# A first feed-forward layer that scales its hidden activations by expert shares and sums in PSUM

## The chip, the core and the metric

The kernel runs on one core of a Trainium2 chip. TensorE (PE in the rows; PEld is its loading of weights) multiplies matrices into the eight banks of PSUM, VectorE (DVE), ScalarE (ACT) and GpSimd (POOL) do the element-wise work, and SyncE (SP) issues transfers. Each engine works through its own instructions in order and waits on semaphores where it needs another's result. The metric is the device time of one execution in microseconds.

## The reference

Input x has 32 sequences of 64 tokens of width 128 (2048 tokens), with a context of the same shape. Two layers follow one another, each with a cross-attention and a feed-forward part on a normed input, added to x:

```python
x = x + _L0_xattn_ref(_layernorm(x), ctx, ...)   # Fourier transforms and quaternion products
x = x + _L0_ffn_ref(_layernorm(x), ...)
x = x + _L1_xattn_ref(_layernorm(x), ctx, ctx, mask, ...)   # 16 heads of width 8
x = x + _L1_ffn_ref(_layernorm(x), ...)
# _L0_ffn_ref: 8 experts and a shared one, hidden width 128
shared = silu(x @ sh_up_w + sh_up_b) @ sh_down_w + sh_down_b
comb = top-2 shares of softmax(x @ gate_w.T), zero for the other experts
h = silu(einsum('nd,edh->neh', x, up_w) + up_b)
ye = einsum('neh,ehd->ned', h, down_w) + down_b
y = einsum('ned,ne->nd', ye, comb) + shared
```

Every expert is computed for every token in this first feed-forward; the share of an expert that a token did not choose is zero.

## The kernel before

The 2048 tokens are 16 tiles of 128, in four groups of four tiles. X holds the running sum, tokens on partitions; xT holds normed tokens turned round, features on partitions. The program runs through stages: the first attention with its transforms (to about 80 us), the first feed-forward (to 194), the second attention (to 288), routing (to 330), and the second feed-forward by gathered expert tiles. Every engine has its instructions written out by hand in one order, and semaphore counts join the orders; no scheduler changes them.

The first feed-forward is 36 units, one for an expert (or the shared one, ORDER puts it first) and a group of four tiles. `unit_of` runs through two halves of the tokens, and in a half through the experts with two groups each. For unit i PE forms the hidden activations of 512 tokens (up-projection, 128 by 512, into `up_b`), ACT applies SiLU with the bias and writes `hid` (two buffers), and PE makes four down-projections (`go_down`) of 128 tokens each into `down_b`, tokens on partitions. DVE's `add_expert` then adds each tile to X, times the token's share `comb` of that expert: four instructions of 128 columns (L856). `go_down` waits until the add of two units before is done. The output biases are a separate sum: `turn_shares` transposes the shares by a product with the identity, ACT copies them to `combT`, `output_biases` multiplies them with the nine bias rows, and DVE adds that to X.

Between the units stand pieces of the neighbouring stages, put there by unit numbers in the text: the rest of the first attention (`value_product`, `untransform`, `add_attention`), norms and transposes of later groups (`norm_stats`, `norm_apply`, `turn_group`), the second half of the routing (`logits`, `route`), and keys, queries and values of the second attention. POOL splits keys and queries into three bf16 parts (`split`), SP stores them and loads them back in another layout (`store_parts`, `load_stack`). SP loads the weights w1 and w2 of the last stage (2 MB each) once the last down-projection is done.

The second attention runs in 32 steps, each half of the heads of a tile. Step n: PE forms scores (`scores`: a mask product and eight bf16 products), DVE takes the row maximum and the difference (L923, L934), ACT the exponential, PE transposes the result (L1285), ACT copies it, PE multiplies with the values (`values`, bank<-Ct,V), and further transposes and the output product follow some steps later. Steps 0 and 1 begin when the last down-projection is done; the last two groups' norms, transposes and queries stand between steps 0 and 4. `keep_busy` adds products whose result is not used: two of 512 columns at steps 0 and 1, and seven of 384 columns ahead of the value product of step 8.

## Time and profile before

| what | value |
|---|---|
| median of three runs | 455.28 us (454.82 to 455.61) |
| the profiled execution, whole | 455.19 us |
| its span, first to last instruction | 453.4 us |
| PE busy | 345.7 us (76%) |
| DVE busy | 245.1 us (54%) |
| ACT busy | 171.5 us (38%) |
| POOL busy | 141.0 us (31%) |
| mean granted clock of TensorE | 0.875 |
| end of the last down-projection | 194.12 us |
| start of the value product of attention step 8 | 243.59 us |

The span is shorter than the whole execution by 1.8 us, which lie around it. The granted clock is a share of full speed: 1.00 is 2.4 GHz, 0.50 is 1.2 GHz, and a value between is a mean over a stretch in which it changed.

### The profile page before, as it was taken

The numbers are of one execution on the slowest core, as the hardware profiler recorded it, in microseconds if no ns is written. First come the engines' busy times: TensorE is split into PE (matmuls) and PEld (weight loads), VectorE is DVE, ScalarE is ACT, GpSimd is POOL, SyncE is SP. The second block draws the span as 40 slices with busy tenths as digits, with TensorE's granted clock in tenths as the row PEclk, the third lists the DMA queues.
The fourth block names the chain that finished last, engine by engine and source line by source line (L and its number), as shares of the span: only waits on it lengthen the run. The fifth ranks groups of instructions, "written<-read, shape, count | busy, mean of one in ns | idle before, by whom it ended". The sixth has DMA issues, their size and how long they took to land.

```text
span 453.4 us, 8044 instructions
## 1 busy us (share of the span) xinstructions
PE 345.7 (76%) x2701; PEld 253.7 (56%) x2701; DVE 245.1 (54%) x795; ACT 171.5 (38%) x341; POOL 141.0 (31%) x157
## 2 busy tenths in 40 slices
PE   1998997739898699986899999691259978877700
PEld 1565555427665477743455666490259977767700
DVE  2654993694458734493343787748913332333222
ACT  7343232402473264624443777420024433333221
POOL 6201020100343232035200000220267777777722
PEclk9999998968999999997558999855559999999955
DMA  7900000000025406301296610020011111211262
GB/s 214 332 2 0 0 1 1 1 0 1 4 67 122 86 19 129 65 1 37 49 375 124 116 27 3 25 69 1 0 42 48 53 47 48 51 44 47 45 186 91
DMA packets 19053, 29.20 MB, mean 64 GB/s; under 512 B 4219, under 2 KB 14570, under 8 KB 17861
## 3 DMA queue, kind: packets, MB, share of 16 engines
q1 hardware_dynamic: 16516, 24.02, 19.9%
q0 software_dynamic: 2496, 4.66, 4.0%
q8 instruction: 23, 0.38, 0.3%
q14 instruction: 18, 0.14, 0.1%
HBM read 21.33 MB, written 7.80 MB: 64 GB/s over the span
## 4 chain that ended last, share of the span: by engine, by line
PE 34%; issue 8%; DVE 8%; POOL 7%; DMA 5%; ACT 1%; SPq 1%; POOLq 0%; DVEq 0%; ACTq 0%
PE bank L1067 25%; POOL arena L490 5%; PE bank L1285 5%; DMA expert_out<-arena,to_i 3%; PE bank L1305 2%; POOL expert_out L504 2%; DMA arena<-normed,from_i 1%; PE bank L1168 1%; DMA shared<-expert_out 1%; DVE shared L1021 1%; DVE stats L687 1%; DVE shared L1019 1%; DVE X L856 1%; ACT Ct L516 1%; SPq L426 1%
## 5 line engine op out<-in xcount | busy, mean ns | idle before, releaser
L463 POOL TENSOR_SCALAR veps<-mv 128x4 f32<-128x4 f32 x16 | 4.0, 250 | 202.2 <-DVE mv L690 202.1
L856 DVE SCALAR_TENSOR_TENSOR X<-bank,comb,X 128x128 f32<-128x128 f32 x144 | 40.2, 344 | 37.9 <-PE bank L1067 37.7
L516 ACT ACTIVATE arena<-bank 128x128 f32<-128x128 f32 (+1 forms) x71 | 23.1, 353 | 98.0 <-PE bank L1375 61.4
L1067 PEld LDWEIGHTS bank<-down_s,w_s 128*128 128x128 f32 x288 | 38.0, 195 | 32.0 <-issue 26.4
L1067 PE MATMUL bank<-down_s,w_s 128*128 128x128 f32 x288 | 39.5, 281 | 13.0 <-DVE X L856 11.2
L490 POOL DMA_INDIRECT arena<-normed,from_i x39 | 38.6, 989 | 19.8 <-issue 10.4
L504 POOL DMA_INDIRECT expert_out<-arena,to_i x39 | 39.4, 1009 | 12.7 <-issue 10.1
L1067 PE MATMUL bank<-arena 128*128 128x128 f32 x312 | 43.2, 283 | 0.0
L1067 PE MATMUL bank<-w_s,arena 128*128 x312 | 42.0, 279 | 0.0
L587 ACT ACTIVATE w_s<-bank,upb_s 128x512 f32<-128x512 f32 x36 | 24.6, 687 | 42.8 <-PE bank L1067 42.6
L1067 PE MATMUL bank<-W,spec 128*128 128x128 f32 (+1 forms) x128 | 39.2, 450 | 1.8 <-ACT arena L516 1.8
L1067 PEld LDWEIGHTS bank<-arena 128*128 128x128 f32 x312 | 39.7, 199 | 0.0
L1067 PEld LDWEIGHTS bank<-w_s,arena 128*128 128x128 f32 x312 | 38.8, 196 | 0.1
L1055 DVE COPY arena<-bank 128x128 f32<-128x128 f32 x39 | 11.4, 292 | 49.9 <-DMA expert_out<-arena,to_i 32.0
L1067 PE MATMUL bank<-xT,up_s 128*128 128x512 f32 x72 | 37.6, 607 | 0.0
L516 ACT ACTIVATE Ct<-bank 128x128 f32<-128x128 f32 (+1 forms) x80 | 28.9, 404 | 17.0 <-PE bank L1067 6.5
L661 ACT ACTIVATE arena<-bank 128x512 f32<-128x512 f32 x39 | 23.3, 597 | 24.9 <-PE bank L1067 24.7
L1042 DVE COPY arena<-w_s 128x512 f32 x39 | 20.4, 522 | 19.0 <-issue 16.2
L631 ACT ACTIVATE qkv<-spec 128x512 f32<-128x512 f32 x32 | 20.2, 632 | 21.5 <-DVE spec L934 21.5
L1375 PE MATMUL bank<-id_s,arena 128*128 128x128 f32 x39 | 12.5, 320 | 19.5 <-DMA arena<-normed,from_i 18.1
L1067 PEld LDWEIGHTS bank<-W,spec 128*128 128x128 f32 x128 | 19.4, 194 | 11.7 <-issue 11.1
L928 DVE RECIPROCAL orec<-bank 128x8 f32<-128x8 f32 x32 | 6.6, 206 | 33.3 <-PE bank L1305 33.3
(179 smaller groups left out, 614.5 us busy)
## 6 DMA issues: line engine op xcount, KB each, us to landing
w_s<-in_w SPq DMA_DIRECT2D x2, 2048.0 KB, 13.8
shared<-expert_out SPq DMA_DIRECT2D x8, 256.0 KB, 5.1
stack<-w_s SPq DMA_DIRECT2D x8, 192.0 KB, 2.8
shared<-stack SPq DMA_DIRECT2D x8, 192.0 KB
stack<-arena SPq DMA_DIRECT2D x8, 192.0 KB, 3.0
arena<-stack SPq DMA_DIRECT2D x8, 192.0 KB
X<-in_x_t SPq DMA_DIRECT2D x4, 256.0 KB, 7.4
Ct<-in_c_t SPq DMA_DIRECT2D x4, 256.0 KB, 7.4
```

Source lines behind the costliest of these rows:

```text
L490: nc.gpsimd.indirect_dma_start(ex[:, i % NX], None, normed[:, :], bass.IndirectOffsetOnAxis(ap=from_i[:, i:i + 1], axis=0)).then_inc(ex_lo ...
L504: nc.gpsimd.indirect_dma_start(expert_out[:, :], bass.IndirectOffsetOnAxis(ap=to_i[:, i:i + 1], axis=0), ey[:, i % 4], None, bounds_check= ...
L516: return nc.scalar.activation(dst, src, ACT.Copy)
L587: nc.scalar.activation(hid[:, i % 2, :], up_b[i % 2][:, :], ACT.Silu, bias=upb0_s[:, e:e + 1]).then_inc(hid_ready, 1)
L631: nc.scalar.activation(prb[:, n % 2, :], sdif[:, n % 2].rearrange("p a k -> p (a k)"), ACT.Exp, scale=-SCALE).then_inc(prb_ready, 1)
L661: nc.scalar.activation(ehT[:, i % 2], eup_b[i % 2][:, :], ACT.Gelu).then_inc(eh_ready, 1)
L856: last = nc.vector.scalar_tensor_tensor(X[:, tile, :], down_b[i % 2][:, t * D:(t + 1) * D], comb[:, tile, e:e + 1], X[:, tile, :], ALU.mul ...
L1042: nc.vector.tensor_copy(w1_now[:, i % NW], w1_s[:, expert, :, :].rearrange("p k h -> p (k h)")).then_inc(w1_taken, 1)
L1055: nc.vector.tensor_copy(ey[:, j % 4], ey_b[j % 2][:, 0:D]).then_inc(ey_ready, 1)
L1067: return nc.tensor.matmul(dst, lhsT, rhs, start=start, stop=stop, **kw)
L1285: last = nc.tensor.transpose(prbT_b[n % 2][:, j * P:(j + 1) * P], prb[:, n % 2, j * P:(j + 1) * P], id_s[:, :])
L1375: nc.tensor.transpose(ext_b[i % 2][:, 0:P], ex[:, i % NX], id_s[:, :]).then_inc(exT_ready, 1)
```

## The change

The units now run group by group (`unit_of`): for each group of four tiles the shared expert first, then the eight experts. The nine down-projections of a group all accumulate in one PSUM bank (`acc_b`), which a product of zeros opens; one DVE instruction per group adds that bank to X (`add_group`). So that the sum can be formed in PSUM, the share is multiplied into the hidden activations: for each unit of an expert PE spreads that expert's shares of the group over 128 partitions (`spread_shares`, a bf16 product with a selecting matrix into `spread_b`), and DVE multiplies the activations by it in place (`scale_hidden`). The shares are held as three bf16 parts, made by POOL (`split_shares`); the output biases are split likewise and are added into the same bank by 12 bf16 products per group. `go_down` follows two units behind the up-projection (LAG), and there are three buffers of activations.

Of the neighbouring work, the second transpose, the first logits and their exponential move forward into the first projections; one inverse transform moves behind the first up-projection; three of the four groups are normed, transposed and given queries inside the stage; and the scores of attention's steps 0 and 1 stand before the last two down-projections. The dummy products (`keep_busy`) are gone. SP issues the third keys and queries ahead of w1, and w2 after the fourth. POOL adds a constant row to X group by group where it did so in one instruction.

On PE, two units in the middle of the stage, before (bank0 and bank1 hold up-projections, bank2 and bank3 down-projections, bank5 shares and biases, bank6 the keys', queries' and values' products):

```order
L1067 MATMUL bank5<-id_s,comb 9x128 x4
L1067 MATMUL bank0<-xT,up0_s 128x512
L1067 MATMUL bank3<-down0_s,w2_s 128x128 x4
L1067 MATMUL bank5<-downb0_s,combT 128x128 x4
L1067 MATMUL bank6<-wv_s,CT 64x64 x16
L1067 MATMUL bank1<-xT,up0_s 128x512
L1067 MATMUL bank2<-down0_s,w2_s 128x128 x4
```

And in the changed kernel, where a new group opens (`W0,bres` is the spreading product, `id_b,nil` the product of zeros, `bias0,W0` the output biases):

```order
L1165 MATMUL bank3<-W0,bres 128x512
L1165 MATMUL bank5<-id_b,nil 128x512
L1165 MATMUL bank5<-down0_s,w2_s 128x128 x4
L1165 MATMUL bank0<-xT,up0_s 128x512
L1165 MATMUL bank2<-W0,bres 128x512
L1165 MATMUL bank5<-down0_s,spec 128x128 x4
L1274 MATMUL bank7<-id_s,xn 128x128 x4
L1165 MATMUL bank1<-xT,up0_s 128x512
L1165 MATMUL bank3<-W0,bres 128x512
L1165 MATMUL bank5<-down0_s,w2_s 128x128 x4
L1165 MATMUL bank5<-bias0,W0 128x128 x12
```

Each unit has a spreading product between its up-projection and an older unit's down-projection, and all down-projections of the group go to bank5.

On PE again, the end of the stage and the first attention steps, before (`mbias,iddup` and `shared,arena` are scores, `id_s,qkv` transposes of the exponentials, `CT,id_s` dummy products, `id_s,xn` a group's transposes, `Ct,V2` values):

```order
L1067 MATMUL bank3<-down0_s,w2_s 128x128 x4
L1067 MATMUL bank0<-mbias,iddup 128x512
L1067 MATMUL bank0<-shared,arena 64x128 x8
L1067 MATMUL bank1<-mbias,iddup 128x512
L1067 MATMUL bank1<-shared,arena 64x128 x8
L1067 MATMUL bank6<-CT,id_s 128x512 x2
L1067 MATMUL bank0<-mbias,iddup 128x512
L1067 MATMUL bank0<-shared,arena 64x128 x8
L1285 MATMUL bank2<-id_s,qkv 128x128 x4
L1067 MATMUL bank6<-CT,id_s 128x512 x2
```

And in the changed kernel:

```order
L1165 MATMUL bank4<-mbias,iddup 128x512
L1165 MATMUL bank4<-shared,arena 64x128 x8
L1165 MATMUL bank5<-down0_s,spec 128x128 x4
L1165 MATMUL bank6<-mbias,iddup 128x512
L1165 MATMUL bank6<-shared,arena 64x128 x8
L1165 MATMUL bank5<-down0_s,w2_s 128x128 x4
L1165 MATMUL bank4<-mbias,iddup 128x512
L1165 MATMUL bank4<-shared,arena 64x128 x8
L1418 MATMUL bank0<-id_s,qkv 128x128 x4
```

The first two score products stand ahead of the last two down-projections, and no dummy product follows.

On DVE at the same place, before (L856 are the weighted adds, L923 and L934 an attention step's maximum and difference, L687 to L704 a group's norm):

```order
L856 SCALAR_TENSOR_TENSOR X<-bank3,comb,X 128x128 x4
L687 BN_STATS stats<-X 128x6 x4
L690 BN_AGGR mv<-stats 128x2 x4
L923 TENSOR_REDUCE smax<-bank0 128x8
L934 SCALAR_TENSOR_TENSOR spec<-smax,bank0 128x512
L704 TENSOR_SCALAR xn<-X,mv,rstd 128x128 x4
L687 BN_STATS stats<-X 128x6 x4
L690 BN_AGGR mv<-stats 128x2 x4
L944 MEMSET bank4 128x128
L944 MEMSET bank5 128x128
L923 TENSOR_REDUCE smax<-bank1 128x8
```

And in the changed kernel (L953 is the multiply by the shares, L958 the group's sum):

```order
L953 TENSOR_TENSOR spec<-spec,bank2 128x512
L1014 TENSOR_REDUCE smax<-bank4 128x8
L1027 SCALAR_TENSOR_TENSOR spec<-smax,bank4 128x512
L953 TENSOR_TENSOR w2_s<-w2_s,bank3 128x512
L1014 TENSOR_REDUCE smax<-bank6 128x8
L1027 SCALAR_TENSOR_TENSOR spec<-smax,bank6 128x512
L1049 MEMSET bank2 128x128
L1049 MEMSET bank3 128x128
L958 TENSOR_TENSOR X<-X,bank5 128x512
L772 BN_STATS stats<-X 128x6 x4
L775 BN_AGGR mv<-stats 128x2 x4
```

Steps 0 and 1 now stand around the last multiply and ahead of the group's sum, and one norm is left behind the stage where there were two.

The core of the diff:

```diff
+NHID = 3
+LAG = 2
+CP = 32
+TURN_AT = {3: (0, 2), 10: (0, 3), 14: (1, 0), 21: (1, 1), 30: (1, 2)}
+KEYS_AT = (8, 9, 11, 12)
+EXP_AT = 13
+CROW_AT = 16
+SHARES_AT = (17, 24)
+QUERIES_AT = (18, 22, 31)
+VALUES_AT = (20, 23, 25, 27)
...
 def unit_of(i):
-    half, r = divmod(i, NE0 * HG)
-    rank_no, q = divmod(r, HG)
-    return rank_no, ORDER[rank_no], half * HG + q
+    g, r = divmod(i, NE0)
+    return r, ORDER[r], g
+def scaled_before(i):
+    g, r = divmod(i, NE0)
+    return NE * g + max(0, r - 1)
...
+        def hid_at(i):
+            u = (i + 1) % NHID
+            return w2_s[:, PT * NG // 2 + u, :, :].rearrange("p k n -> p (k n)") if u < 2 else \
+                spec[:, 1].rearrange("p a c k -> p (a c k)")
...
+        turn_b = {(r, g): bank[g % 2] if r == 2 else bank[7] for r in range(PT) for g in range(NG)}
+        turn_b[0, 1], turn_b[1, 3] = bank[6], bank[5]
+        up_b, spread_b, acc_b, logit_b = bank[0:2], bank[2:4], bank[4:6], [bank[7], bank[3]]
         side_b = bank[6]
-        s_b, prbT_b, o_b, ot_b, y_b = bank[0:2], bank[2:4], bank[4:6], bank[6], bank[7]
+        s_b, prbT_b, o_b, ot_b, y_b = [bank[4], bank[6]], bank[0:2], bank[2:4], bank[7], bank[5]
...
-            load("w1", w1_s[:, :, :, :], w1)
-            load("w2", w2_s[:, :, :, :], w2)
             for c in range(2, NG):
                 load_keys(c)
                 load_queries(c)
+                if c == 2:
+                    load("w1", w1_s[:, :, :, :], w1)
+            load("w2", w2_s[:, :, :, :], w2)
...
+                if j == 14:
+                    exp_logits(0, 0, NT // 2)
...
+            def scale_hidden(i):
+                k = scaled_before(i)
+                dve.wait_ge(hid_ready, i + 1)
+                dve.wait_ge(spread_ready, k + 1)
+                nc.vector.tensor_tensor(hid_at(i), hid_at(i), spread_b[k % 2][:, :], ALU.mult).then_inc(scaled_ready, 1)
+            def add_group(g):
+                dve.wait_ge(down_ready, NE0 * (g + 1))
                 v = X[:, g * GT:(g + 1) * GT, :].rearrange("p t d -> p (t d)")
-                nc.vector.tensor_tensor(v, v, share_b[:, :], ALU.add).then_inc(dbias_added, 1)
+                nc.vector.tensor_tensor(v, v, acc_b[g % 2][:, :], ALU.add).then_inc(group_added, 1)
+                dve.wait_ge(group_added, g + 1)
...
+            for i in range(UNITS - LAG):
+                if i % NE0:
+                    scale_hidden(i)
+                if i == 0:
+                    query_key_rows(NG - 1)
                 if i == 1:
-                    value_product(NG - 1)
+                    norm_apply(1, NG - 2)
+                    query_key_sums(NG - 1)
+                if i == 3:
+                    value_rows(NG - 1)
                 if i == 4:
+                    value_sums(NG - 1)
+                if i == 7:
                     add_attention(NG - 1)
                     dve.wait_ge(att_added, NG)
                     norm_stats(1, NG - 1)
-                if i == 5:
+                if i == 8:
                     norm_apply(1, NG - 1)
-                if i == 10:
+                if i == EXP_AT - 1:
                     logit_differences(1, 0, NT // 2, NT)
-                if i == 13:
+                if i == EXP_AT + 1:
                     route(1, TOP_EPS, NT // 2, NT)
-                if i == 17:
-                    dve.wait_ge(down_added, i)
-                    norm_stats(2, 0)
-                    norm_apply(2, 0)
-                    dve.wait_ge(down_added, i + 1)
-                    norm_stats(2, 1)
-                if i == 18:
-                    norm_apply(2, 1)
-                if i == UNITS - 1:
-                    dve.wait_ge(down_added, i)
-                    norm_stats(2, 2)
+                if i % NE0 == 1 and 1 < i < NE0 * (NG - 1) + 2:
+                    add_group(i // NE0 - 1)
+                    norm_stats(2, i // NE0 - 1)
+                if i % NE0 == 2 and 2 < i:
+                    norm_apply(2, i // NE0 - 1)
...
+            scale_hidden(UNITS - 2)
+            attend(0)
+            scale_hidden(UNITS - 1)
+            attend(1)
+            dve.wait_ge(scaled_ready, NE * NG)
+            for b in range(2):
+                last = nc.vector.memset(o_b[b][:, 0:P], 0.0)
+            last.then_inc(o_filled, 1)
+            add_group(NG - 1)
+            norm_stats(2, NG - 1)
+            attend(2)
+            norm_apply(2, NG - 1)
+            for n in range(3, NS + 8):
+                attend(n)
...
             def go_down(i):
                 rank_no, e, g = unit_of(i)
-                pe.wait_ge(hid_ready, i + 1)
-                if i >= 2:
-                    pe.wait_ge(down_added, i - 1)
+                if rank_no == 0:
+                    pe.wait_ge(hid_ready, i + 1)
+                    if g == 1:
+                        pe.wait_ge(att_added, NG - 1)
+                    if g >= 2:
+                        pe.wait_ge(group_added, g - 1)
+                else:
+                    pe.wait_ge(scaled_ready, scaled_before(i) + 1)
+                if rank_no == 0:
+                    mm(acc_b[g % 2][:, :], nil[:, :], id_b[0:CP, :].unsqueeze(1).to_broadcast([CP, GT, P]), stop=False)
                 for t in range(GT):
-                    last = mm(down_b[i % 2][:, t * D:(t + 1) * D], hid[:, i % 2, t * P:(t + 1) * P], down0_s[:, e, :])
+                    last = mm(acc_b[g % 2][:, t * D:(t + 1) * D], hid_at(i)[:, t * P:(t + 1) * P], down0_s[:, e, :],
+                              start=False, stop=(rank_no == NE and t == GT - 1))
...
+            def spread_shares(i):
+                rank_no, e, g = unit_of(i)
+                k = scaled_before(i)
+                if k == 0:
+                    pe.wait_ge(select_ready, 1)
+                if k >= 2:
+                    pe.wait_ge(scaled_ready, k - 1)
+                pe.wait_ge(comb_turned_copied, g + 1)
+                mm(spread_b[k % 2][:, :], select[:, e, :], comb_turned[:, g % 2, :]).then_inc(spread_ready, 1)
...
+            turn_shares(0)
+            for i in range(UNITS + LAG):
+                if i < UNITS:
+                    rank_no, e, g = unit_of(i)
+                    if i >= 2:
+                        pe.wait_ge(hid_ready, i - 1)
+                    mm(up_b[i % 2][:, :], up0_s[:, e, :], xT[:, g * GC:(g + 1) * GC]).then_inc(up_ready, 1)
+                    if i == 0:
+                        untransform(2)
+                        turn_shares(1)
+                    if rank_no:
+                        spread_shares(i)
+                if i == UNITS:
+                    pe.wait_ge(mbias_ready, 1)
+                    scores(0)
+                if i == UNITS + 1:
+                    pe.wait_ge(whole_copied, NG + HG + 1)
+                    scores(1)
+                if i >= LAG:
+                    go_down(i - LAG)
+                if i < UNITS and rank_no == 4:
+                    output_biases(g)
+                if i == 6:
+                    untransform(NG - 1)
+                if i in TURN_AT:
+                    turn_group(*TURN_AT[i])
+                if i == 11:
+                    logits(0, 0, 2)
+                    logits(0, 0, 3)
+                if i in KEYS_AT:
+                    keys(KEYS_AT.index(i))
+                if i == CROW_AT:
+                    constant_row()
+                if i in SHARES_AT:
+                    turn_shares(HG + SHARES_AT.index(i))
+                if i in QUERIES_AT:
+                    queries(QUERIES_AT.index(i), side_b)
+                if i in VALUES_AT:
+                    values_of(VALUES_AT.index(i))
...
-                if n == KEEP_AT:
-                    keep_busy(o_b[n % 2][:, P:GC], KEEP)
...
-                if n < 2:
-                    keep_busy(ot_b[:, :], 2)
                 if n + 2 < NS:
                     scores(n + 2)
-                if n == 0:
-                    pe.wait_ge(down_added, UNITS)
                 if n < NS:
                     turn_probs(n)
-                if n in (1, 3):
-                    turn_group(1, HG + n // 2)
-                if n in (2, 4):
-                    queries(HG + (n - 2) // 2, turn_b[1][0])
...
+                if n == 3:
+                    turn_group(1, 3)
+                if n == 4:
+                    queries(3, y_b)
```

## Rows read from the trace of the kernel before

**Rows 1.** Busy time by stretches: us, PE, PEld, DVE, ACT, POOL, PEclk, DMA share, GB/s.

```profile
76.40:80.60 4.20, 4.20 (x12) 1.94 (x12) 0.45 (x2) 0.00 (x0) 0.00 (x0) 0.59 0.00 0
...
80.61:194.12 113.51, 95.87 (x618) 68.36 (x616) 69.89 (x262) 47.90 (x76) 23.49 (x27) 0.95 0.23 49
...
206.90:210.40 3.50, 1.66 (x22) 0.50 (x20) 0.34 (x2) 2.44 (x5) 2.10 (x3) 0.96 0.01 2
...
221.00:237.00 16.00, 16.00 (x154) 9.35 (x147) 8.12 (x21) 8.29 (x18) 2.29 (x3) 0.50 0.76 284
```

**Rows 2.** Timeline of PE, end of the first projections: start, us, instruction, [idle before <-releaser].

```profile
69.42 0.63 PE L1168 MATMUL bank<-id_s,w_s 128*128 128x128 f32 x4 [1.27 <-ACT xT L516]
...
74.62 1.92 PE L1067 MATMUL bank<-gate_s,xT 128*128 128x8 f32 x16 [1.26 <-ACT xT L516]
```

**Rows 3.** Timeline of PE in the first feed-forward stage.

```profile
94.92 2.05 PE L1067 MATMUL bank<-down_s,w_s 128*128 128x128 f32 x8 [5.67 <-DVE X L856]
...
100.39 3.78 PE L1067 MATMUL bank<-qkv,inv_s 128*128 128x256 f32 x8 [3.42 <-DVE qkv L752]
...
143.72 1.13 PE L1067 MATMUL bank<-down_s,w_s 128*128 128x128 f32 x8 [1.89 <-DVE X L856]
...
171.43 1.04 PE L1067 MATMUL bank<-id_s,comb 128*9 128x128 f32 x8
172.41 1.12 PE L1067 MATMUL bank<-xT,up_s 128*128 128x512 f32 x2
...
174.35 1.15 PE L1067 MATMUL bank<-downb_s,combT 9*128 9x128 f32 x8
```

**Rows 4.** Timeline of PE: bf16 products, and the rows that follow them.

```profile
59.84 0.44 PE L1067 MATMUL bank<-bsplit,dcb 96*128 96x128 bf16 x2
60.12 0.59 PE L1067 MATMUL bank<-dft_s,xn 128*128 128x256 f32 x2
...
194.05 0.39 PE L1067 MATMUL bank<-mbias,iddup 64*128 64x512 bf16 x1
...
195.38 1.98 PE L1067 MATMUL bank<-CT,id_s 128*128 128x512 f32 x4
```

**Rows 5.** Groups of DVE by shape: count | busy us, mean ns | idle before <-releaser.

```profile
L856 DVE SCALAR_TENSOR_TENSOR X<-bank,comb,X 128x128 f32<-128x128 f32 x144 | 40.2, 344 | 37.9 <-PE bank L1067 37.7
...
L864 DVE TENSOR_TENSOR X<-X,bank 128x512 f32<-128x512 f32 x4 | 2.8, 688 | 0.4
```

**Rows 6.** Timeline of PE: end of the stage, and value products of attention's steps.

```profile
191.82 2.30 PE L1067 MATMUL bank<-down_s,w_s 128*128 128x128 f32 x16
...
223.96 0.63 PE L1067 MATMUL bank<-Ct,V 128*18 128x64 f32 x16
...
230.41 0.63 PE L1067 MATMUL bank<-Ct,V 128*18 128x64 f32 x16
...
243.59 0.42 PE L1067 MATMUL bank<-Ct,V 128*18 128x64 f32 x16
...
247.64 0.42 PE L1067 MATMUL bank<-Ct,V 128*18 128x64 f32 x16
```

**Rows 7.** Timeline of DVE behind the last weighted add.

```profile
195.20 0.86 DVE L687 BATCH_NORM_STATS2 stats<-X 128x6 f32<-128x128 f32 x4
...
196.40 0.65 DVE L923 TENSOR_REDUCE smax<-bank 128x8 f32<-128x512 f32 x1
197.09 0.69 DVE L934 SCALAR_TENSOR_TENSOR spec<-smax,bank 128x512 f32<-128x512 f32 x1
198.00 1.11 DVE L704 TENSOR_SCALAR xn<-X,mv,rstd 128x128 f32<-128x128 f32 x4 [0.23 <-POOL rstd L465]
```

**Rows 8.** Timeline of SP's queue, and the DMA issues by line (KB each, us to landing).

```profile
226.24 3.77 SPq L387 DMA_DIRECT2D shared<-stack  x6
230.05 2.18 SPq L387 DMA_DIRECT2D arena<-stack  x6
...
w_s<-in_w SPq DMA_DIRECT2D x2, 2048.0 KB, 13.8
```

More of the change, by code:

```diff
@@ L353, in _ @@
             load("gate0", gate_s[0][:, :], gate0)
+            load("sel3", sel3_s[:, :], sel3)
             load("cT", CT[:, :], c_T)
@@ L753, in product, with rows_of, query_key_rows, query_key_sums @@
                 return ins
[L755 removed]
+            def rows_of(g):
+                return kv[:, g % 2].rearrange("p c t d -> p c (t d)")
+            def query_key_rows(g):
                 dve.wait_ge(kv_copied, GT * (g + 1))
                 dve.wait_ge(q_copied, g + 1)
[L758 to L759 removed]
+                product_rows(qk, left[:, g % 2], rows_of(g)[:, 0:8])
+            def query_key_sums(g):
+                step(product_sums(qk))
                 settle()
[L762 to L763 removed]
+            def value_rows(g):
+                product_rows(qkv[:, g % 2], qk, rows_of(g)[:, 8:16])
+            def value_sums(g):
                 if g >= 2:
                     dve.wait_ge(att_ready, g - 1)
[L766 removed]
+                product_sums(qkv[:, g % 2]).then_inc(qkv_ready, 1)
+            def query_key_product(g):
+                query_key_rows(g)
+                query_key_sums(g)
+            def value_product(g):
+                value_rows(g)
+                value_sums(g)
             def add_attention(g):
@@ L916, in _, with attend @@
                 NS + 6: (norm_stats, 2), NS + 7: (norm_stats, 3)}
-            for n in range(NS + 8):
+            def attend(n):
                 m = n - 4
@@ L1167, in turn_group @@
                 for t in range(GT):
[L1168 removed]
+                    last = nc.tensor.transpose(turn_b[r, g][:, t * P:(t + 1) * P], xn_at(r + 1, g)[:, t, :], id_s[:, :])
                 last.then_inc(turned, 1)
@@ L1258, in _ @@
-            wvr = wv_s[:, :].rearrange("p (h r d) -> p r h d", h=HP, r=2)
+                    for a in range(PT):
+                        mm(acc_b[g % 2][:, t * D:(t + 1) * D], comb_turned[:, g % 2, t * P:(t + 1) * P], downb_parts[:, a, :],
+                           start=False, stop=False)
             def scores(n):
```

312 lines of the change are left out of this document (153 added, 159 removed).

## The prediction

> **What bounds the kernel now.** I read the profile from the coarse to the fine: first the mean granted clock and the busy time by stretches, then the chain of work that ended last, then the timeline of each engine where that chain changes hands. The chain runs through TensorE (PE) for most of the stretch from 155 to 284 us, so PE's time is what has to be accounted for there; the reader should look for PE's idle time and for PE's clock, for nothing else counts on that path.
>
> Three losses stand out. In the feed-forward stage, from the end of the first projections to the last down-projection, PE works 95.87 of 113.51 us [rows 1]: 17.6 us are idle. Two single waits show whose they are, 5.67 us for VectorE's (DVE's) weighted adds into X and 3.42 us for the value product that stands behind those adds in DVE's order [rows 3]. Just ahead of the stage PE waits 1.27 and 1.26 us for copies by ScalarE (ACT) [rows 2], and its clock is 0.59 for 4.20 us [rows 1]. Behind the stage lies the largest loss: the last down-projection ends at 194.12, attention's value product of step 8 starts only at 243.59 [rows 6]. That is 49.5 us for nine of 32 steps, while two later steps take 243.59 to 247.64, 2.03 us each. The reason is first the order (two feed-forward sums, two norms, two transposes and two query products stand between the first steps) and then the clock: it falls at about 210, behind 3.50 us in which PE worked 1.66, and stays at 0.50, the level of 1.2 GHz, from 221 to 237 although PE is busy for all 16 us [rows 1]. A step takes 3.22 us there (223.96 to 230.41 is two steps [rows 6]). Only the written-in dummy products before 243.59 bring it back to 1.00.
>
> **The change, part by part.** The sum is made against the profiled execution: 455.19 us, of which 453.4 is the span; it lies 0.09 us under the median of 455.28.
>
> *Start of the stage.* The second transpose gets a bank of its own, the logits move one tile earlier and the exponential ahead of a copy. The two waits (1.27 + 1.26) go. The 8-column gate products no longer stand just ahead of the last projection, behind which the clock fell; if it holds, 4.20 x (1 - 0.59) = 1.7 us more. The two transposed copies now run back to back on ACT and hold the next spectrum copy up by about 0.4. Projection ends at 80.6 - 3.8 = 76.8.
>
> *PE's work in the stage.* 95.87 busy, less 2.4 for the stretch at half clock around 94 to 104 (half of the inverse transform's 3.78 us [rows 3] and some products beside it): 93.5. Out: four times the share transposes (171.43 to 172.41, 0.98) and the bias products (1.15) [rows 3], 8.5. In: 32 products that spread an expert's share over 128 partitions, bf16, 512 columns. The trace has two like them: a 128- and a 512-column bf16 product with 96 rows take 59.84 to 60.12 together, 0.28; the mask product is busy 0.39 [rows 4]. I take 0.25, nearer to the first since its rows and columns are the same: 8.0, bounds 7.0 to 12.5. Four zeroing products at 0.25: 1.0. Sixteen share transposes and 48 bias products in bf16, 128 columns: at 0.06 (a fifth of 0.28, as 128 is of 640 columns) 1.0 and 2.9, at the price of the present fp32 ones (0.25 each) 4.0 and 12. One transpose of a group (0.5, one pass where the share transposes have two) and one query product (1.0; the up-projection of the same shape is busy 1.12 [rows 3]) move in from behind the stage, and two score steps (194.05 to 195.38, 1.3 [rows 4]). Sum 93.5 - 8.5 + 8.0 + 1.0 + 3.9 + 1.5 + 1.3 = 100.7.
>
> *Waits that stay.* DVE's cost per unit falls from four weighted adds (0.344 each, 144 in all) to one 512-wide multiply with a PSUM operand, 0.69 [rows 5], and the down-projection now follows two units behind, so a unit's up-projection and spreading product cover each multiply. POOL's splitting of the shares and biases into bf16 parts is new, four small operations each: that of the first shares runs while PE finishes the projection, that of the second between two key splits some two units ahead of its reader; if that cover is gone PE waits for it once, a microsecond or two. Not hidden, all three estimates: 1.4 for ACT's five copies of the last projection, which PE now waits for before the stage instead of doing an inverse transform; 2.0 behind units 1 and 2, between whose multiplies DVE does the 512-wide operations of the last complex product (0.69 each, as [rows 5]); 1.2 for the second routing pass, behind which PE waits 1.89 now [rows 3]. Together 4.6.
>
> The stage ends at 76.8 + 100.7 + 4.6 = 182.1, against 194.1: **12.0 us** earlier.
>
> *Handover.* Prices from DVE [rows 7]: row maximum 0.65, difference 0.69, statistics 1.2, norm 1.1; ACT's exponentials and copies I take at 0.6 like these, a quarter of a microsecond less for a small one. Count from the first score product. PE does scores 0, down-projection 34 and scores 1 by 2.2; DVE does step 0's maximum and difference by 2.1 and the last multiply by 2.8; the last down-projection ends at 3.8. Then DVE is the bound: difference 1 until 4.2, the PSUM fill 0.3, the group's sum 0.7, statistics to 6.4, step 2 to 7.8, the norm to 8.9, step 3 to 10.2, step 4 to 11.7. PE waits 0.8 for step 2 and 0.5 for step 3, transposes the last group at 12.2, waits 0.6 behind ACT's copy of it, and does the last query product at 15.3; ACT's two copies of that stand ahead of exponential 5, which costs PE 1.2 more. The value product of step 4 starts about 20 us after the count's start, and with 2.03 us a step that of step 8 at 28.1, which is 24.3 after the stage's end. Before it is 49.5: **25.2 us** less. In it lie the dummy products that are gone, and the steps at 2.03 in place of 3.2.
>
> *Queues.* SP now issues the third keys and queries before the weight loads. The stores of the last queries still stand ahead of them, and come about 20 us after the count's start; 12 loads then take 3.77 + 2.18 us to issue [rows 8], and step 16 reads them 37 us after the start, so nothing waits. POOL's constant row is added by groups instead of at once and is not on the path.
>
> Behind step 8 nothing is changed, so the rest moves as a block: 455.2 - 12.0 - 25.2 = **418 us**.
>
> **Rivals.**
> *The clock falls in the handover and stays down.* There are no dummy products any more. For it: the waits listed above, and the row in which PE, busy all 16 us, stays at 0.50. Against it: the waits I count are 0.5 to 1.2 us with work between them, where PE stood idle for 1.84 of the 3.50 us before the fall. Each step at half clock costs 3.22 - 2.03 = 1.2 us. If the clock falls in step 3 or 4, 28 steps lose 34: 452, and between 440 and 455 for a fall somewhat later or earlier.
> The Trainium skill (TensorE: Matmul & The Clock Gate, "What's actually happening") describes the throttled state as the default which the engine's activity releases. By that rule attention would lift the clock by itself and this rival would be worth some three steps at half clock, 422; the 16 busy us at 0.50 speak against it, and I follow the row.
> *Slower than before.* The same mechanism, at one place: the clock falls already where PE waits for the last multiply, ahead of step 0. Then all 32 steps lose 38 and the handover itself about 3: 459. It ends on the other side only if at least 31 of the 32 steps run at half clock, since 37 / 1.2 is 31.
> *The stage gets no shorter.* If the small bf16 products cost what the fp32 ones do, work is 100.7 + 3 + 9 + 4.5 = 117, the stage ends at 199, 5 us later than now, and only the handover is left: 435. Against it, 0.28 us for two bf16 products.
> *The fourth keys are late.* They are asked for after 16 score steps, now behind a 2 MB weight load, and read eight steps (16 us) later. Twelve loads issue in 6 us and the two weight loads now land together in 13.8 [rows 8], 7 for one: with some microseconds of transfer behind the issue that is 0 to 6 us of waiting, and with a fall of the clock ten steps at 1.2 more: 424 to 436.
>
> **How the numbers follow.** Forecast 0.67 (408 to 428; the ends are 6 us either way from the prices of the bf16 products and the reserve, and 4 from the handover). No shorter stage 0.05, late keys 0.07, clock down after some steps 0.13, clock down throughout or worse 0.08. The range from 408 to 448 leaves out 0.03 below, half of the clock's 0.13 and the slow case: 0.18. A measurement can tell about 0.2% (0.9 us) from no change. Faster: all but the slow case and a thin slice of the clock case around 455: 0.89; same 0.03; slower 0.08.
>
> **What would show it.** In the profile after: PE nearly without idle time from the first units to the last; a spreading product every 2.0 to 2.8 us with 0.2 to 0.35 us to the next instruction; one DVE multiply of 0.69 a unit and no weighted adds; the last down-projection near 182; value product 8 some 24 us behind it, and steps of 2.03 us from step 5 on with the clock at 1.00. Steps of 3.2 us would say that the clock rival came; a stage that ends after 190, that I priced PE's new work too low; a wait of PE ahead of step 24 on a transfer, the late keys.

## The result, and the profile after

The changed kernel takes **447.19 us** (446.87 to 447.95), the kernel before 455.05 beside it; the ratio is 0.9837, with an interval of 0.9805 to 0.9868. It is 1.6% faster, 8 us where 37 were forecast, clear of the noise; 447 lies just inside the range of 408 to 448. The profiled execution takes 446.87 us, its span is 445.0 (453.4 before). In several kernels of the experiments below PE's clock falls in some executions and holds in others, so that their times form two groups; there all of them are given.

Two rows of the profile's page, the span in 40 slices, tell most of it: PE's busy tenths and the granted clock.

```profile
PE   0999899889999999889999999671279969787700
PEclk9999999999999999985555555855579998999955
```

A slice is 11.1 us. The clock falls in the eighteenth (189 to 200) and stays at half for the seven that follow, to the end of attention. No dummy products lift it there, as they did before. The columns of the next rows are those of [rows 1]: busy time by engine, then the granted clock.

```profile
76.83:180.24 103.41, 98.65 (x678) 68.36 (x677) 55.85 (x147) 50.38 (x79) 33.50 (x43) 1.00 0.27 58
190.00:194.00 4.00, 2.79 (x32) 1.37 (x32) 2.10 (x5) 2.44 (x6) 0.18 (x1) 1.00 0.02 4
194.00:196.00 2.00, 1.68 (x28) 1.07 (x30) 0.38 (x2) 2.00 (x6) 1.85 (x3) 1.00 0.00 0
196.00:197.00 1.00, 1.00 (x12) 0.80 (x8) 1.00 (x3) 0.67 (x2) 0.90 (x1) 0.56 0.00 0
207.43:280.28 72.85, 72.85 (x695) 43.86 (x695) 36.05 (x100) 35.80 (x78) 0.00 (x0) 0.52 0.35 83
```

The first row is the feed-forward stage: 98.65 of 103.41 us busy at full clock, where it was 95.87 of 113.51 [rows 1]. The next three are the fall, behind 4 us in which PE worked 2.79. The last is attention from value product 8 to value product 31: PE is busy all the time, at a clock of 0.52, which but for the last microseconds is the lower level, 1.2 GHz. Before, the same 23 steps took 243.59 to 287.71 at a clock of 1.00:

```profile
243.59:287.71 44.12, 44.04 (x695) 28.37 (x695) 34.25 (x100) 31.88 (x77) 0.00 (x0) 1.00 0.26 51
```

Here is PE's timeline in the stage: its first wait, a wait behind unit 2, a spreading product and the output biases, up to the last down-projection.

```profile
78.42 0.39 PE L1165 MATMUL bank<-id_b,comb_parts 128*96 128x128 bf16 x4 [1.44 <-ACT arena L594]
...
90.55 0.39 PE L1165 MATMUL bank<-W,bres 96*128 96x512 bf16 x1 [1.16 <-DVE w_s L953]
...
106.33 0.38 PE L1165 MATMUL bank<-W,bres 96*128 96x512 bf16 x1
106.55 1.05 PE L1165 MATMUL bank<-down_s,w_s 128*128 128x128 f32 x8
...
118.09 0.84 PE L1165 MATMUL bank<-bias,W 96*128 96x128 bf16 x12
118.76 1.08 PE L1165 MATMUL bank<-xT,up_s 128*128 128x512 f32 x2
...
179.08 1.16 PE L1165 MATMUL bank<-down_s,w_s 128*128 128x128 f32 x8 [0.36 <-DVE w_s L953]
```

A spreading product stands 0.22 us ahead of the next instruction, twelve bias products 0.67. And in the handover, from the scores of step 7 to step 6's transposes, and value product 8:

```profile
192.69 0.41 PE L1165 MATMUL bank<-shared,arena 96*64 96x128 bf16 x8
194.32 0.66 PE L1418 MATMUL bank<-id_s,qkv 128*128 128x128 f32 x4 [1.21 <-ACT qkv L716]
194.90 0.42 PE L1165 MATMUL bank<-Ct,V 128*18 128x64 f32 x16
...
196.18 1.12 PE L1418 MATMUL bank<-id_s,qkv 128*128 128x128 f32 x4
...
207.43 0.63 PE L1165 MATMUL bank<-Ct,V 128*18 128x64 f32 x16
```

The same four transposes take 0.66 us before the fall and 1.12 behind it. The wait of 1.21 us is for exponential 5, which stands behind ACT's two copies of the last queries. The three waits before it, 0.99, 0.74 and 0.54 us, stand ahead of the scores of steps 4 and 5 and of the transposes of step 4. On DVE the multiply by the shares is one operation a unit (20 in this group, 12 more of 684 ns in the group of the third buffer of activations):

```profile
L953 DVE TENSOR_TENSOR w_s<-w_s,bank 128x512 f32<-128x512 f32 x20 | 13.4, 678 | 16.4 <-ACT w_s L674 16.3
```

This stands where four weighted adds a unit stood [rows 5]. So the account of the 8 us: the last down-projection ends at 180.24 (179.08 + 1.16) in place of 194.12, 13.9 earlier. Value product 8 starts at 207.43 in place of 243.59 [rows 6], 36.2 earlier. Value product 31 starts at 280.28 in place of 287.71, 7.4 earlier; the last microsecond of the span's 8.4 lies behind it. **28.7 us are given back between steps 8 and 31**, all with PE busy.

### The profile page after: what moved, and what is told of

Its sections match the earlier page's. It is cut to its first block, busy times and chain, and to the rows that moved or that the text cites. A ratio compares the mean times of both kernels' runs of the same rounds, so it can differ in the third digit from the quotient of the medians.

```text
span 445.0 us, 7988 instructions
## 1 busy us (share of the span) xinstructions
PE 357.6 (80%) x2715; PEld 260.4 (59%) x2715; DVE 229.6 (52%) x683; ACT 176.1 (40%) x343; POOL 146.8 (33%) x174
## 4 chain that ended last, share of the span: by engine, by line
PE 32%; DVE 9%; issue 7%; POOL 7%; DMA 6%; SPq 1%; ACT 1%; POOLq 0%; DVEq 0%; ACTq 0%
PE bank L1165 21%; PE bank L1418 6%; POOL arena L568 4%; PE bank L1436 2%; DMA arena<-normed,from_i 2%; DMA expert_out<-arena,to_i 2%; POOL expert_out L582 2%; DMA shared<-expert_out 1%; DVE shared L1119 1%; PE bank L1274 1%; PE bank L1442 1%; DVE smax L1014 1%; DVE shared L1117 1%; SPq L461 1%; DVE spec L1027 1%
## 5 line engine op out<-in xcount | busy, mean ns | idle before, releaser
L594 ACT ACTIVATE Ct<-bank 128x128 f32<-128x128 f32 (+1 forms) x80 | 31.4, 405 | 33.7 <-PE bank L1418 24.6
L1165 PE MATMUL bank<-W,spec 128*128 128x128 f32 (+1 forms) x128 | 38.1, 442 | 1.8 <-ACT arena L594 1.8
L1153 DVE COPY arena<-bank 128x128 f32<-128x128 f32 x39 | 11.3, 291 | 49.9 <-DMA expert_out<-arena,to_i 28.7
L1418 PE MATMUL bank<-id_s,qkv 128*128 128x128 f32 x128 | 32.2, 400 | 1.8 <-ACT qkv L716 1.8
L1140 DVE COPY arena<-w_s 128x512 f32 x39 | 19.3, 496 | 19.4 <-issue 16.8
L1165 PEld LDWEIGHTS bank<-down_s,w_s 128*128 128x128 f32 x192 | 24.8, 191 | 7.6 <-issue 5.5
L1014 DVE TENSOR_REDUCE smax<-bank 128x8 f32<-128x512 f32 x32 | 22.0, 688 | 12.9 <-PE bank L1165 12.8
L1165 PE MATMUL bank<-down_s,w_s 128*128 128x128 f32 x192 | 25.8, 277 | 0.4 <-DVE w_s L953 0.4
L1418 PEld LDWEIGHTS bank<-id_s,qkv 128*128 128x128 f32 x128 | 21.0, 201 | 6.4 <-ACT qkv L716 3.9
```

The lines of the kernel that those rows point to most:

```text
L594: return nc.scalar.activation(dst, src, ACT.Copy)
L1014: step(nc.vector.tensor_reduce(smax[:, n % 2, :], sv, AX.X, ALU.max))
L1140: nc.vector.tensor_copy(w1_now[:, i % NW], w1_s[:, expert, :, :].rearrange("p k h -> p (k h)")).then_inc(w1_taken, 1)
L1153: nc.vector.tensor_copy(ey[:, j % 4], ey_b[j % 2][:, 0:D]).then_inc(ey_ready, 1)
L1165: return nc.tensor.matmul(dst, lhsT, rhs, start=start, stop=stop, **kw)
L1418: last = nc.tensor.transpose(prbT_b[n % 2][:, j * P:(j + 1) * P], prb[:, n % 2, j * P:(j + 1) * P], id_s[:, :])
```

## The experiments

Theory C says that these 28.7 us are the clock's fall at 196 and nothing else. Rival A says that the steps are slow for another reason (DVE, ACT, transfers in the new order). On the cause of the fall, theory W takes the one wait of 1.21 us ahead of step 5, theory M all of PE's idle time in the handover.

**The dummy products put back.** The seven of the kernel before, at the same place:

```diff
...
+                if n == 8:
+                    keep_busy(o_b[n % 2][:, P:GC], 7)
```

> The changed kernel with the seven dummy products of the kernel before put back ahead of value product 8 (7 x 384 columns; they took 237.15 to 243.59, 6.4 us, there). Theory C, the clock: the missing 29 us are the steps at half clock from step 5 to step 30, and nothing else slows them. Then step 8 moves from 207.4 to 213.9 and 23 steps of 2.03 us end at 260.6 in place of 280.3: 447 - 20 = 427 us, clock 1.00 from about 212 on. Rival A, the rate: in the new order of banks and queues the steps are limited by DVE, ACT or transfers anyway, and the records' clock is only a companion. Then steps stay at 3.2 us behind the dummy products: 447 + 6 = 453. Rival D: the dummy products don't lift the clock in this order: 453 as well, but with the clock at 0.50.

Executions of 423.4, 423.8, 442.1 and 442.7 us. In the profiled one, 423.8:

```profile
PEclk9999999999999999997699998555599999989955
...
207.25 5.47 PE L1165 MATMUL bank<-CT,id_s 128*128 128x384 f32 x14
212.65 0.42 PE L1165 MATMUL bank<-Ct,V 128*18 128x64 f32 x16
214.73 0.42 PE L1165 MATMUL bank<-Ct,V 128*18 128x64 f32 x16
```

The clock fell at 195 here too, the dummy products lifted it, and the steps behind them take 2.08 us. This is theory C, 3 us better than expected, and rival A falls: the order of steps and transfers is the same behind step 8, and at the higher clock the steps take 2.08 us. The two executions of 442 have no trace; their mean granted clock is 0.86 and 0.87, against 0.90 in the two of 423.

**The single wait filled.** One dummy product ahead of the transposes of step 5, into the bank that they will write:

```diff
+AHEAD, FILL = {}, {5: 1}
...
+            def fill(n, times):
+                pe.wait_ge(prbT_copied, n - 1)
+                keep_busy(prbT_b[n % 2][:, :], times)
...
+                if n in FILL:
+                    fill(n, FILL[n])
                 if n < NS:
                     turn_probs(n)
```

> The changed kernel with one dummy product (512 columns, about 0.95 us) in PE's single longest wait of the handover, the 1.21 us ahead of the transposes of step 5. Theory W: this one wait lets the clock fall. Then it holds at 1.00 past 196, steps 5 to 31 take 2.03 us, the last value product is near 249 instead of 280, and the time is 447 - 31 = 416. Theory M: the clock falls because of all of PE's idle time since the stage's end (0.99 + 0.74 + 0.54 + 1.21 us), so that one filled wait is too little or only puts the fall off by some steps: 440 to 447. Rival A (the rate is limited elsewhere): 447 at any clock.

413.8, 415.0, 415.9 and 427.3 us; ratio of the first three to the kernel before 0.9117 (0.9085 to 0.9150). PE's timeline at the place:

```profile
192.92 1.12 PE L1166 MATMUL bank<-CT,id_s 128*128 128x512 f32 x2
194.20 0.66 PE L1427 MATMUL bank<-id_s,qkv 128*128 128x128 f32 x4 [0.15 <-ACT qkv L717]
...
196.06 0.66 PE L1427 MATMUL bank<-id_s,qkv 128*128 128x128 f32 x4
...
212.12 0.37 PE L1166 MATMUL bank<-mbias,iddup 64*128 64x512 bf16 x1 [0.46 <-DMA arena<-stack]
...
228.94 0.37 PE L1166 MATMUL bank<-mbias,iddup 64*128 64x512 bf16 x1 [0.58 <-DVE spec L1028]
```

Step 6's transposes stay at 0.66, steps of 2.03 us follow, and the expected 31 us are there. That is theory W for the fall at 196, with one limit: the filling also takes the sum of the four waits from 3.48 us to 2.42. No run fills another wait and leaves this one, so whether this wait or the sum decides stays open. Two new waits show here: 0.46 us ahead of step 16's scores for the third keys, and 0.58 ahead of step 24's. The view puts the second down to DVE's difference, but the one that step 24 needs, step 22's, had ended at 226.98, before PE fell idle; by the program only the fourth keys and queries are left.

**The wait shortened without dummy products.** ACT's second copy of the last queries goes behind exponential 5:

```diff
                 if n == 4:
-                    copy_whole(NG + 3, y_b)
+                    act.wait_ge(whole_ready, 2 * NG)
+                    act.wait_ge(parts_stored[1], 32)
+                    nc.scalar.activation(whole_at(2 * NG - 1), y_b[:, :], ACT.Identity, bias=bq_s[:, :])
+                if n == 5:
+                    nc.scalar.activation(parts_at(2 * NG - 1)[:, 0], y_b[:, :], ACT.Identity,
+                                         bias=bq_s[:, :]).then_inc(whole_copied, 1)
```

> The changed kernel with ACT's second copy of the last queries (0.68 us) moved one step later, so that exponential 5 starts 0.68 us earlier; PE's wait ahead of step 5 should fall from 1.21 to about 0.5 us without any dummy product. Theory W (this one wait lets the clock fall): it holds, 2.03 us a step, 447 - 31 = 416. Theory M (all of the idle time together): the clock still falls, some steps later at most: 440 to 447. Rival A: 447 at any clock.

414.5, 436.2, 437.8 and 440.3 us. The profile is of 437.8:

```profile
193.69 0.66 PE L1423 MATMUL bank<-id_s,qkv 128*128 128x128 f32 x4 [0.63 <-ACT qkv L716]
...
213.76 0.58 PE L1170 MATMUL bank<-mbias,iddup 64*128 64x512 bf16 x1 [2.62 <-DMA arena<-stack]
```

The wait is 0.63, and the clock holds past 196, as W has it. Then it falls elsewhere, at 213, in a wait of 2.62 us for the third keys, which the faster steps now reach before they have landed. So the 437.8 has a second cause, not theory M; the two other long executions have no trace.

**The kernel before without its dummy products** (`KEEP = 0`).

> The kernel before without its seven dummy products ahead of value product 8; the short ones ahead of steps 0 and 1 stay. Theory C: the clock stays at 0.50 from 210 until near the end of attention, as in the changed kernel. Step 8 comes 6.4 us earlier and 23 steps lose up to 1.2 us each, 27 us: 455 + 21 = 476. Rival A: without them only their own 6.4 us go: 449. Rival L: attention lifts its own clock after some ten or twenty steps: 455 to 468.

479.2 us, ratio 1.0517 (1.0469 to 1.0565), against 476 by theory C. The clock's row of the profiled execution:

```profile
PEclk9999999869999999975555555575558989999965
```

The seven products that the change drops were worth 24 us to the kernel before.

**Third keys earlier.** On SP's queue the store of the last queries (which waits for POOL until about 197) moves behind the third keys and queries:

```diff
-            for c in range(2, NG):
-                store_parts(QUERY, c)
+            store_parts(QUERY, 2)
...
                 if c == 2:
+                    store_parts(QUERY, 3)
                     load("w1", w1_s[:, :, :, :], w1)
```

With the dummy product ahead of step 5:

> The kernel with one dummy product in the wait ahead of step 5, and on SP's queue the loads of the third keys and queries ahead of the store of the last queries (before, they stood behind that store and began at 198.7; step 7's scores, which free their buffers, end at 192.8). Theory K, late third keys: the loads start about 6 us earlier, the 0.46 us that PE waited ahead of step 16's scores for the keys is gone, and so is the cause of another fall of the clock in some executions (427 among 414 to 416): 413, executions within 2 us of each other. Rival: the clock's luck in some executions has another cause: median near 415, some still above 425.

With the split copy in its place:

> The kernel with ACT's copy of the last queries split over two steps and no dummy product, with the third keys and queries loaded ahead of the store of the last queries. Theory K: its clock fell at 213 only because PE stood 2.62 us for the third keys ahead of step 16's scores; with the keys there in time it holds at 1.00 to the end of attention: 437 - 23 = 414. Rival M (all idle time of the handover together, or any chance idle time later): it falls again within some steps: 430 to 445.

With the dummy product and three more in the other waits:

> As the one with the dummy product ahead of step 5 and the early third keys, with three more of 512 columns: ahead of the scores of steps 4 and 5 (PE waits 0.99 and 0.74 there) and ahead of the transposes of step 4 (0.54). Theory W: the wait ahead of step 5 alone decides, so the three bring nothing and cost what they stick out, 0 to 0.6 us: 413 to 414. Theory M: the idle time together decides, so the clock is held more surely and the executions lie closer together: 412 to 413 and none above 420.

All three missed, though the second's times are those of its rival M: 413.5, 437.4, 437.6, 437.9 and 443.3 us; 412.1, 431.3, 438.1 and 440.2; 413.8, 413.9, 417.3, 428.3, 430.3 and 438.6. The wait for keys is gone, the clock holds past 196 in each profile, and it falls all the same, at 212, 230 and 212. The first kernel's timeline of PE:

```profile
208.30 0.29 PE L1166 MATMUL bank<-Ct,V 128*18 128x64 f32 x5
210.00 0.40 PE L1166 MATMUL bank<-Ct,V 128*18 128x64 f32 x11 [1.41 <-issue]
```

and the second's:

```profile
210.43 0.33 PE L1170 MATMUL bank<-Ct,V 128*18 128x64 f32 x9 [1.95 <-issue]
...
228.63 0.49 PE L1423 MATMUL bank<-id_s,qkv 128*128 128x128 f32 x3 [2.36 <-issue]
```

PE stops in the middle of a group of sixteen value products, at 228 in the middle of four transposes; "issue" means that the profile shows nothing it waits for. In the third kernel it stops for 2.04 us up to 210.84. The length of a stop alone does not decide on the clock: it fell at 212 behind 1.41 us in the first kernel, and held in the second behind 1.95, to fall behind 2.36. What goes with the stops is a packet on the instruction queue. The transfers of the first kernel from 207.0 to 207.5 (queue: packets, MB, share of 16 engines):

```profile
q8 instruction: 1, 0.02, 15.4%
```

Such a packet starts in the half microseconds from 207.0, 207.5 and 208.0 in the three kernels, and PE goes on at 210.00, 210.43 and 210.84; the second stop in the second kernel ends at 228.63, behind a packet from 225.5 on. Meanwhile the first 2 MB load of weights is under way, and the DMA engines are 0.97 to 1.02 busy from 208 to 210 (0.83 from 226 to 228.5, at the second stop). That gives theory F: PE's own instructions come late behind the weights. It is argued and not shown: the view does not name the engine that a packet is for, and the load alone makes no stop. In the profile of 413.8 us above such a packet starts at 213.0, the DMA engines are 1.07 busy from 212 to 214, and PE works on without one. The Trainium skill (Runtime: NRT & Kernel Launch, "Instruction fetch mechanics") says that an engine fetches its instructions in 16 KiB blocks by a DMA queue of its own, and takes that as hidden. The 0.02 MB packet agrees with the first; if theory F holds, the stops of 1.4 to 2.4 us do not agree with the second.

**The kernel before with its waits filled**, `FILL = {1: 1, 2: 2, 3: 2, 4: 2}` dummy products ahead of those value products, none ahead of 8:

> The kernel before with dummy products (384 columns) in the waits of its own handover, one ahead of value product 1 and two each ahead of 2, 3 and 4, and without the seven ahead of 8. Theory C and W: the clock holds past 210; the last waits shrink with it, steps of 2.03 us from about 217 on put value product 8 near 226 in place of 243.6: 455 - 18 = 437. Then the change itself is worth about 23 us at the same clock (437 against 414). Rival: PE's idle time here is too long for it and the clock falls all the same, without the seven to lift it: 470 to 480.

473.4 us, ratio 1.0377 (1.0308 to 1.0445): a miss, but for the reason of the 2.62 us above. The clock holds past 210, and then

```profile
239.09 0.39 PE L1067 MATMUL bank<-wo_s,Ct 128*128 128x128 f32 x2
248.72 0.58 PE L1067 MATMUL bank<-mbias,iddup 64*128 64x512 bf16 x1 [9.25 <-DMA arena<-stack]
```

PE stands 9.25 us for the third keys, which are queued behind 4 MB of weights, and the clock falls there. In the kernel before no such wait shows, as its steps came there later, by the half clock and the dummy products.

**The weights behind attention.** In both kernels nothing reads them before the last experts. The edit to the changed kernel (in the first two kernels the store of the last queries stands in place of the first load, as above):

```diff
-                if c == 2:
-                    load("w1", w1_s[:, :, :, :], w1)
+            sp.wait_ge(s_ready, NS)
+            load("w1", w1_s[:, :, :, :], w1)
             load("w2", w2_s[:, :, :, :], w2)
```

With dummy product and early keys, then with split copy and early keys, then the split copy alone, then in the kernel before with filled waits:

> The kernel with one dummy product ahead of step 5 and the third keys loaded early, whose two 2 MB loads of the last experts' weights now wait until the last score product is done (about 243), instead of standing between the third and the fourth keys (198 to 228). What it has to tell: in the three profiles with early keys PE stood still for 1.4, 1.9, 2.4 and 2.0 us near 209 and 227 with nothing to wait for, while the DMA engines were 0.77 to 1.02 busy, and the clock fell 2 us later. Theory F: PE's own instructions came late there, behind the weights. Then without the weights no such stop is left, the clock holds at 1.00 to the end of attention in each execution: 411 to 414, within 2 us of each other; the weights land near 260, before they are read at about 293. Rival M (the clock falls by chance at any small idle time): half of the executions still 425 to 443. Rival S: the late weights now hold up the last experts: 418 or more in each.

> The kernel with the split copy and the early third keys, no dummy product anywhere, and the weights loaded behind the last score product. Theory F: 411 to 413 in each execution, the clock at 1.00 from 106 to the end of attention, although PE still waits 0.99, 0.74, 0.54 and 0.6 us in the handover. Rival M: it needs the dummy products; 425 to 445 in half or more of the executions.

> The kernel with the split copy and the weights behind the last score product, but with the third keys and queries back behind the store of the last queries, as in the change. It tells the late start of these loads from the weights that stand behind them. Where the loads went early, they were issued from 193.1 to 197.6 and the DMA engines were done with them near 207.5, ten microseconds behind the last issue. Theory L, the late start: issued from about 199.5 to 204, they land near 213 to 214 also without the weights; PE waits about 2 us ahead of step 16's scores, the clock falls at 213, 436 to 438. Theory B, the weights take the keys' bandwidth: without them the keys land some microseconds earlier, in time, and the clock holds: 412 to 414.

> The kernel before with the waits of its handover filled by dummy products (none ahead of step 8) and the weights loaded behind the last score product. With the weights ahead of them, the third keys came late: PE stood from 239.5 to 248.7, the clock fell at 243 and stayed down, 473 us in all. Theory F and K: without the weights in the way that wait shrinks from 9.2 to 0 to 2 us, the clock holds, and value product 8, which was at 230.5 there, is followed by 23 steps of 2.03 us: 455 - 13 = 442, which makes the change worth about 29 us at the same clock. Rival: the third keys are late all the same since their loads stand behind the stores of the last queries, the clock falls: 455 to 470.

The first: 413.1, 413.6, 415.9, 416.6 and 428.1 us. The second: 412.1, 412.5, 412.6, 413.1 and 442.2, ratio of the first four 0.9054 (0.9007 to 0.9100); each of the five beats both kernels, without a dummy product in the handover. Its profile from step 6 on, with no stop of PE and no fall:

```profile
196.00:206.00 10.00, 10.00 (x158) 6.31 (x159) 7.89 (x22) 7.52 (x19) 1.35 (x2) 1.00 0.81 144
206.00:216.00 10.00, 10.00 (x162) 6.47 (x158) 7.96 (x23) 7.12 (x18) 0.00 (x0) 1.00 0.61 117
...
226.00:236.00 10.00, 10.00 (x158) 6.39 (x150) 7.83 (x24) 7.16 (x18) 0.00 (x0) 1.00 0.01 2
```

Both profiles are without a stop, as theory F has it, and both are of executions in which the clock held. With the early keys 10 of 15 executions took over 425 us; with the weights moved as well, 2 of 10 did. So the place of the weights matters; that instructions come late is the likely reason. Theory M, that filling the last wait is too little, is out: PE still waits 0.99, 0.74, 0.54 and 0.63 us in the handover of the second kernel. But theory F wanted every execution at 411 to 414, and one of five in either kernel is long, untraced, with a mean granted clock of 0.885 and 0.844 where the others have 0.91 to 0.92. So something still lets the clock fall; that stays open. The third: 412.9, 414.0, 437.1 and 439.8. Its profile, of 412.9, has a gap of 0.65 us ahead of step 16 (put down to a DVE difference that this step does not need), where L wanted 2 and B none. Whether the late start of the keys makes the two long executions is not shown, as they have no trace, and neither theory is settled. The fourth: 440.5 us, ratio 0.9623 (0.9556 to 0.9691), as expected, though by another way in part: the clock fell at 205 and was back at 212, behind a first dummy product. The wait for keys is gone. So with attention behind step 8 at full clock in both, the change is worth an estimated 440.5 - 412.6 = 28 us, less what those 7 us cost the kernel before. The two also differ in the split copy, the order of the loads and the dummy products.

## Why the prediction was wrong

- *Start of the stage*, 76.8: the last projection's bias products begin at 76.55, and the first product of the stage waits 1.44 us for ACT's copies where 1.4 were put down; the waits of [rows 2] are gone. Right.
- *PE's work in the stage*, 100.7: busy time is 98.65. The spreading product costs 0.22 (0.25), the bias products 0.67 / 12 = 0.056 (0.06). Right, 2 us under; the rival of the unshortened stage is out.
- *Waits that stay*, 4.6: 103.41 - 98.65 = 4.8. The 1.4 came as 1.44, the 2.0 behind units 1 and 2 as 0.64 + 1.16. The 1.2 for the second routing pass did not come; 0.41 and 0.70 for norms and 0.36 for the last multiply came in its place, so there the sum is right by luck. The stage ends at 180.24 for 182.1: 13.9 us for 12.0.
- *Handover*: the waits came as 0.99, 0.74, 0.54 and 1.21 for 0.8, 0.5, 0.6 and 1.2, each behind the engine named. Value product 4 starts 18.7 us after the first scores (194.90 less 176.24), for about 20; value product 8 comes 27.2 behind the stage's end for 24.3, and by then three steps had run at half clock. The order was read rightly.
- ***"Behind step 8 nothing is changed, so the rest moves as a block"*, at 2.03 us a step: this is the step that failed.** The block took 72.85 us for 44.12. The order there is indeed unchanged, but its pace hung on a clock that the dropped dummy products had brought back up. The 25.2 us of the handover counted their removal as a gain of some 6 us; without them the kernel before loses 24. In place of the step the runs showed a clock that stays at its lower level from 196 to near 278, which cost 28.7 us behind step 8.
- *The rival that the clock falls in the handover and stays down* came: at 196, ahead of step 6's transposes, for 447 us in its bracket of 440 to 455. It had 0.13. So the measured time lies in the range of 408 to 448 only because the range takes in half of this rival; the sum behind 418 has no part in it. What was set against it, that 0.5 to 1.2 us of waiting with work between them is less than the 1.84 in 3.50 us before the old fall, was no reason: with the last of those waits filled or halved the clock held past 196. The rows held a nearer case: the clock of 0.59 ahead of the old stage [rows 1] came behind waits of 1.27 and 1.26 us [rows 2], hardly longer than the 1.2 that was reckoned. The prediction put that fall down to the 8-column gate products alone, and no run separates the two. Nor is a wait's length enough: in the changed kernel the clock held behind 1.44 us at 78.42. I had reckoned the wait ahead of step 5 at 1.2 us and named its cause, and did not ask what in the order would keep PE busy there. One dummy product in it gives 413.8, 4 us under the forecast.
- From 207.43 to 280.28 PE was busy without a gap, and the clock rose only near 278. The Trainium skill's rule (TensorE: Matmul & The Clock Gate, "What's actually happening"), that activity lifts the throttle, does not agree with that stretch, and the 422 that the prediction reckoned by it did not come.
- *Late keys*, 0.07: not in the changed kernel, whose slow steps hide them, nor in the profile with the seven dummy products put back. But with full clock from step 5 on and the old order of loads they came: 0.46 us for the third keys and 0.58 for the fourth with one dummy product, 2.62 for the third with the split copy. The forecast counted on full clock there, so the two causes would have met even if the first had been avoided. *Slower throughout* did not come: the clock held ahead of step 0.

## What to carry to other kernels

Before products that only keep PE busy are dropped, ask what the clock does in each wait that is left, and price the whole stretch behind the first of them at half clock; here a fall behind a wait of 1.21 us cost 29. Mend the wait by order first (split a copy, put a store behind a load), since that costs PE no time. When a stage gets faster, look again at every transfer that its slowness hid, and keep large loads that nobody needs yet away from stretches where PE must not stop.

## What the runs showed of the hardware

PE can stop for 1.4 to 2.4 us with nothing to wait for, while an instruction packet of 0.02 MB and a 2 MB load share the DMA engines; with the load moved, two profiles show no stop, but one with the load in place shows none either. And the granted clock stayed low through some 70 us of unbroken small products (0.50 from 207 to near 278), but rose under seven dummy products that took 5.5 us.
